# An FFN's second product as three f16 products split by GpSimd, and an inverse transform with its table stationary in column tiles

### Which function is being tuned?

```python
def _L1_attn_ref(x, theta_attn, phi_ffn, w1, b1, w2, b2, gamma1, beta1, gamma2, beta2):
    attn = _quantum_attn(x, theta_attn)
    x1 = _layernorm(x + attn, gamma1, beta1)
    q = _quantum_ffn(x1, phi_ffn)                              # 8 numbers per token
    h = jax.nn.relu(jnp.einsum('bsq,fq->bsf', q, w1) + b1)     # 2048 per token
    ffn = jnp.einsum('bsf,ef->bse', h, w2) + b2                # 128 per token
    return _layernorm(x1 + ffn, gamma2, beta2)
...
    U_plus = jnp.fft.irfft(Vf[None, :, :, None] * Uf_p[:, :, None, :], n=n, axis=1)[:, :sl]
...
t = t + _L1_attn_ref(_ln_t(t), ...)
t = t + _L1_ffn_ref(_ln_t(t), ...)      # the filter; its inverse transform ends the kernel
```

### What was edited?

In the strip stage the Relu writes fp32 into a ring of four tiles, and GpSimd splits each into two f16 halves (`hhi`, `hlo`). The second product is then the sum of three f16 products: `hhi*w2hi + hhi*w2lo + hlo*w2hi`. The weights are scaled by the largest absolute values of w1, b1 and w2, found in the weight preparation, and VectorE takes the scale back where it reads the sum. GpSimd's window copies move to the middle of the step before. In the last stage the table is the stationary operand: four products of 32 stationary and 512 moving columns write to four column tiles of one bank, ScalarE copies the bank, TensorE transposes it in four pieces, and VectorE adds it in one instruction instead of four.

```diff
@@ load_token_weights
+            pe.wait_ge(mx_ready, 1)
+            pe.transpose(ps[1][0:2, 0, :], mx[:], ident[:]).then_inc(w2t, 1)
+            pe.wait_ge(mx_ready, 2)
+            pe.matmul(ps[2][:, 0, 0:2], ones[:], mdiag[:], start=True, stop=True).then_inc(w2t, 1)
...
+            ch.then(v.tensor_reduce(mx[:, 0:1], w1_in[:].rearrange("p k q -> p (k q)"), AX.X, ALU.max,
+                                    apply_absolute_value=True))
+            v.tensor_reduce(mx[:, 1:2], w2_in[:].rearrange("p k f -> p (k f)"), AX.X, ALU.max,
+                            apply_absolute_value=True).then_inc(mx_ready, 1)
...
+            ch.link(v.tensor_scalar(w1_in[:], w1_in[:], gain[:, 1, 0:1], None, ALU.mult))
             three_parts(v, ch, w1_in[:], [t[:] for t in rest], [t[:] for t in part])
...
             for n in range(4):
-                v.tensor_copy(tok["w2T"][:, 4 * n:4 * n + 4, :], ps[4 + n][:]).then_inc(done, 1)
+                at = slice(4 * n, 4 * n + 4)
+                ch.link(v.tensor_scalar(tok["w2hi"][:, at, :], ps[4 + n][:], gain[:, 1, 1:2], None, ALU.mult))
+                v.scalar_tensor_tensor(out=tok["w2lo"][:, at, :], in0=ps[4 + n][:], scalar=gain[:, 1, 1:2],
+                                       in1=tok["w2hi"][:, at, :], op0=ALU.mult, op1=ALU.subtract).then_inc(done, 1)
@@ strips
-        h = sb("st_h", [P, FT, STOK])
+        hr = [sb(f"st_hr{n}", [P, STOK]) for n in range(4)]
+        hhi, hlo = sb("st_hhi", [P, FT, STOK], F16), sb("st_hlo", [P, FT, STOK], F16)
@@ pe_output
-            pe.wait_ge(S[("relu_even", "relu_odd")[f % 2]], 8 * k + f // 2 + 1)
+            pe.wait_ge(S["h_split"], 2 * (FT * k + f + 1))
             for r in range(NPAIR):
-                mm = pe.matmul(psF[:, r * P:(r + 1) * P], h[:, f, r * P:(r + 1) * P], tok["w2T"][:, f, :],
-                               start=(f == 0 and r == 0), stop=(f == FT - 1), skip_group_check=True)
+                cols = slice(r * P, (r + 1) * P)
+                for n, (hp, wp) in enumerate(((hhi, "w2hi"), (hhi, "w2lo"), (hlo, "w2hi"))):
+                    mm = pe.matmul(psF[:, cols], hp[:, f, cols], tok[wp][:, f, :], start=(f == 0 and r == 0 and n == 0),
+                                   stop=(f == FT - 1 and n == 2), skip_group_check=True)
@@ act_relu
-            if u == 0 and n == 0:
-                wait(act, "ffn_done", k)
-            act.activation(h[:, 2 * u + n, :], psH[:], ACT.Relu).then_inc(S[("relu_even", "relu_odd")[n]], 1)
+            wait(act, "h_split", 2 * (FT * k + 2 * u + n - 3))
+            act.activation(hr[(2 * u + n) % 4][:], psH[:], ACT.Relu).then_inc(S[("relu_even", "relu_odd")[n]], 1)
@@ dve_fin1
-            v.tensor_tensor(flat(y), psF[:], flat(x1b), ALU.add).then_inc(S["ffn_read"], 1)
+            v.scalar_tensor_tensor(out=flat(y), in0=psF[:], scalar=tok["fgain"][:, 0:1], in1=flat(x1b),
+                                   op0=ALU.mult, op1=ALU.add).then_inc(S["ffn_read"], 1)
@@ pool_step
-            if att:
-                pool_windows(pool, i)
...
+            if ffn:
+                pool_split(pool, i - 2, 0, FT // 2)
+            if more:
+                pool_windows(pool, i + 1)
+            if ffn:
+                pool_split(pool, i - 2, FT // 2, FT)
+
+        def pool_split(pool, k, a, z):
+            if a == 0:
+                wait(pool, "ffn_done", k)
+            for f in range(a, z):
+                pool.wait_ge(S[("relu_even", "relu_odd")[f % 2]], 8 * k + f // 2 + 1)
+                pool.tensor_tensor(pool_cell[:], one_cell[:], one_cell[:], ALU.mult)
+                pool.tensor_copy(hhi[:, f, :], hr[f % 4][:]).then_inc(S["h_split"], 1)
+                pool.wait_ge(S["h_split"], 2 * (FT * k + f) + 1)
+                pool.tensor_tensor(hlo[:, f, :], hr[f % 4][:], hhi[:, f, :], ALU.subtract).then_inc(S["h_split"], 1)
@@ spectral_inverse
-        SUB, NBUF, NBANK = 4, 6, 8
+        SUB, NBUF, NBANK = 4, 6, 3
...
         @block.tensor
+            def turn(n):
+                pe.wait_ge(copied, n + 1)
+                if n >= NBANK:
+                    pe.wait_ge(added, n - NBANK + 1)
+                for b in range(B):
+                    mm = pe.transpose(psC[n % NBANK][:, P * b:P * b + P], rowmaj[n % NBANK][:, P * b:P * b + P], ident[:])
+                mm.then_inc(turned, 1)
...
-                for b in range(B):
-                    for s in range(SUB):
-                        at = NBIN * (SUB * b + s)
-                        mm = pe.matmul(ps[n % NBANK][:, at:at + NBIN], yt[n % NBUF][0:rows[g], s, P * b:P * b + P],
-                                       f2[0:rows[g], g, 2 * (SUB * c + s) + q, :], start=(b == 0 and s == 0), stop=False,
-                                       skip_group_check=True)
+                for s in range(SUB):
+                    mm = pe.matmul(psR[n % NBANK][NBIN * s:NBIN * s + NBIN], f2[0:rows[g], g, 2 * (SUB * c + s) + q, :],
+                                   yt[n % NBUF][0:rows[g], s, :], start=True, stop=True)
                 mm.then_inc(done, 1)
+                if n:
+                    turn(n - 1)
+            turn(len(jobs) - 1)
+        @block.scalar
+                act.copy(rowmaj[n % NBANK][:], psR[n % NBANK][:]).then_inc(copied, 1)
         @block.vector
-                for b in range(B):
-                    part = view[:, q, b, NBIN * (1 - g):NBIN * (2 - g), SUB * c:SUB * c + SUB]
-                    ins = v.tensor_tensor(part, ps[n % NBANK][:, SUB * NBIN * b:SUB * NBIN * (b + 1)]
-                                          .rearrange("e (n a) -> e a n", n=SUB), part, ALU.add)
-                ins.then_inc(added, 1)
+                part = view[:, q, :, NBIN * (1 - g):NBIN * (2 - g), SUB * c:SUB * c + SUB]
+                v.tensor_tensor(part, psC[n % NBANK][:].rearrange("e (b n a) -> e b a n", b=B, n=SUB), part, ALU.add)\
+                    .then_inc(added, 1)
```

More of the change, by code:

```diff
@@ L39 @@
 U_SCALE = 1024.0
+H_SCALE = 2048.0
+W2_SCALE = 1024.0
+W_TINY = 1.0e-18
 TWO_PI = 2.0 * math.pi
@@ L312, in load_token_weights @@
         th = ctx.enter_context(nc.sbuf_tensor("tw_th", [P, NQB], F32))
+        mx = ctx.enter_context(nc.sbuf_tensor("tw_mx", [P, 2], F32))
+        mrow = ctx.enter_context(nc.sbuf_tensor("tw_mrow", [2, 1], F32))
+        mdiag = ctx.enter_context(nc.sbuf_tensor("tw_mdiag", [2, 2], F32))
+        ones = ctx.enter_context(nc.sbuf_tensor("tw_ones", [2, P], F32))
+        gain = ctx.enter_context(nc.sbuf_tensor("tw_gain", [P, 2, 2], F32))
         ps = [ctx.enter_context(nc.psum_tensor(f"tw_ps{n}", [P, 4, P], F32)) for n in range(8)]
-        rows_in, w1_s, w2_s, b1_s, b1t, split, stacked, w1t, w2t, done = (
+        rows_in, w1_s, w2_s, b1_s, b1t, split, stacked, w1t, w2t, done, mx_ready = (
             ctx.enter_context(nc.semaphore("tw_" + n))
-            for n in ("rows_in", "w1_in", "w2_in", "b1_in", "b1t", "split", "stacked", "w1t", "w2t", "done"))
+            for n in ("rows_in", "w1_in", "w2_in", "b1_in", "b1t", "split", "stacked", "w1t", "w2t", "done", "mx_ready"))
         block = ctx.enter_context(nc.Block())
@@ L347, in _ @@
             v.wait_ge(b1t, 1)
+            ch.then(v.memset(ones[:], 1.0))
             ch.link(v.tensor_copy(w1_in[:, :, NQB], ps[0][:, 0, 0:FT]))
+            v.wait_ge(w2_s, 16)
+            ch.then(v.tensor_reduce(mx[:, 0:1], w1_in[:].rearrange("p k q -> p (k q)"), AX.X, ALU.max,
+                                    apply_absolute_value=True))
+            v.tensor_reduce(mx[:, 1:2], w2_in[:].rearrange("p k f -> p (k f)"), AX.X, ALU.max,
+                            apply_absolute_value=True).then_inc(mx_ready, 1)
+            v.wait_ge(mx_ready, 1)
+            ch.wait()
+            v.wait_ge(w2t, 2)
+            ch.link(v.tensor_reduce(mrow[:], ps[1][0:2, 0, :], AX.X, ALU.max))
+            ch.link(v.tensor_scalar(mrow[:], mrow[:], W_TINY, None, ALU.max))
+            v.tensor_scalar(mdiag[:], ident[0:2, 0:2], mrow[:, 0:1], None, ALU.mult).then_inc(mx_ready, 1)
+            v.wait_ge(w2t, 3)
+            ch.link(v.tensor_copy(gain[:, 0, :], ps[2][:, 0, 0:2]))
+            ch.link(v.reciprocal(gain[:, 1, :], gain[:, 0, :]))
+            ch.then(v.tensor_scalar(gain[:, 1, 0:1], gain[:, 1, 0:1], H_SCALE / (NQB + 1), None, ALU.mult))
+            ch.then(v.tensor_scalar(gain[:, 1, 1:2], gain[:, 1, 1:2], W2_SCALE, None, ALU.mult))
+            ch.then(v.tensor_scalar(tok["fgain"][:], gain[:, 0, 0:1], gain[:, 0, 1:2],
+                                    (NQB + 1) / (H_SCALE * W2_SCALE), ALU.mult, ALU.mult))
+            ch.wait()
+            ch.link(v.tensor_scalar(w1_in[:], w1_in[:], gain[:, 1, 0:1], None, ALU.mult))
             three_parts(v, ch, w1_in[:], [t[:] for t in rest], [t[:] for t in part])
@@ L419, in strips @@
         qstack = sb("st_qstack", [P, NPAIR, NST, NQB + 1], BF16)
-        cell, one_cell = sb("st_cell", [P, 1]), sb("st_one", [P, 1])
-        h = sb("st_h", [P, FT, STOK])
```

(55 more changed lines are left out.)

### What does the profiler show before the change?

The page is one execution under the profiler, slowest core; times in us unless marked ns, Lnnn a source line. Parts: engine busy times, 40 slices in busy tenths (PEclk is TensorE's granted clock), DMA queues, the critical chain, the costliest instruction groups (busy, mean ns, idle before and its releaser), DMA issues. The chain is left out here.

```text
span 4812.8 us, 149078 instructions
## 1 busy us (share of the span) xinstructions
PE 3879.7 (81%) x60937; PEld 3000.9 (62%) x60937; DVE 3017.3 (63%) x9964; ACT 2326.4 (48%) x5096; POOL 437.5 (9%) x644
## 2 busy tenths in 40 slices
PE   0798888888888889888885224699999799897798
PEld 0566666666766667666664212477777577665598
DVE  4366676776776777777674443477777677665511
ACT  0345545454454554554541112477777577665500
POOL 1000100101001010010001000111111111111000
PEclk9678898897898888888886557799999999998855
DMA  7100000000000000000002347433333433434364
GB/s 274 32 14 16 18 16 19 20 16 18 16 22 18 16 20 20 16 18 16 21 7 86 57 105 219 89 75 75 75 74 73 89 75 72 82 79 89 84 193 141
DMA packets 262344, 296.58 MB, mean 62 GB/s; under 512 B 129917, under 2 KB 196109, under 8 KB 256325
## 3 DMA queue, kind: packets, MB, share of 16 engines
q1 hardware_dynamic: 261777, 289.42, 23.5%
q0 software_dynamic: 32, 0.00, 0.0%
HBM read 155.85 MB, written 133.52 MB: 60 GB/s over the span
## 5 line engine op out<-in xcount | busy, mean ns | idle before, releaser
L1719 DVE COPY cm_W<-cm_ring 128x512 f32<-128x512 f32 x1472 | 956.9, 693 | 293.9 <-PE cm_ring L1588 280.6
L1678 ACT COPY cm_W<-cm_ring 128x512 f32<-128x512 f32 x1472 | 934.9, 701 | 328.7 <-PE cm_ring L1588 327.8
L1608 PE MATMUL cm_Zp<-cm_W,cm_X 128*16 128x128 f32 x23552 | 816.2, 276 | 23.8 <-issue 23.0
L1608 PEld LDWEIGHTS cm_Zp<-cm_W,cm_X 128*16 128x16 f32 x23552 | 583.0, 97 | 122.2 <-issue 39.4
L606 PE MATMUL st_psF<-k_w2T,st_h 128*128 128x128 f32 x4096 | 594.0, 295 | 0.0
L546 PE MATMUL st_psT<-k_ident,st_Pr 128*98 128x128 f32 x2048 | 389.6, 322 | 245.4 <-ACT st_Pr L666 155.2
L666 ACT ACTIVATE st_Pr<-st_Sm,st_nmax 128x196 f32<-128x196 f32 x1024 | 455.8, 447 | 255.7 <-DVE st_nmax L762 254.9
L1588 PE MATMUL cm_ring<-cm_V,cm_M 54*128 54x128 f16 x11776 | 512.1, 220 | 72.6 <-DMA cm_M<-mrows 47.4
L606 PEld LDWEIGHTS st_psF<-k_w2T,st_h 128*128 128x128 f32 x4096 | 522.1, 203 | 77.7 <-issue 76.9
L1588 PEld LDWEIGHTS cm_ring<-cm_V,cm_M 54*128 54x128 f16 x11776 | 347.4, 95 | 266.5 <-issue 218.0
L546 PEld LDWEIGHTS st_psT<-k_ident,st_Pr 128*98 128x98 f32 x2048 | 252.1, 147 | 372.5 <-ACT st_Pr L666 220.0
(11 more groups left out here) (289 smaller groups left out, 4763.9 us busy)
## 6 DMA issues: line engine op xcount, KB each, us to landing
st_strip<-xn_strips SPq DMA_DIRECT2D x32, 746.0 KB, 4.2
cm_Y<-y_bins SPq DMA_DIRECT2D x46, 512.0 KB, 4.0
zd<-cm_Zs SPq DMA_DIRECT2D x184, 128.0 KB, 4.0
cm_Zt<-zd SPq DMA_DIRECT2D x46, 512.0 KB, 3.6
yinv<-cm_Yi SPq DMA_DIRECT2D x46, 512.0 KB, 3.0
xn_strips<-pr_xpad SPq DMA_DIRECT2D x32, 490.0 KB, 9.9
cm_M<-mrows SPq DMA_DIRECT2D x48, 288.0 KB
y_bins<-fw_y SPq DMA_DIRECT2D x32, 384.0 KB
```

Of the source, the lines that this page charges most:

```text
L1608: mm = pe.matmul(Zp[32 * j:32 * j + 16, s // 4, P * (s % 4):P * (s % 4) + P], X[unit % 2][:, n, r, 1 - w:3 - w].rearrange("d v s b -> d (v ...
L1678: act.copy(w_part(r, 2 * k + n, 1), ring[n][:, 1, :].rearrange("d (s c) -> d c s", c=2 * BINS))\
L1719: v.tensor_copy(w_part(r, 2 * k + n, 0), ring[n][:, 0, :].rearrange("d (s c) -> d c s", c=2 * BINS))\
```

### How fast was the old version?

| | |
|---|---|
| time, median of 3 runs | 4804.03 us (4789.08 to 4808.61) |
| the profiled execution, its time / its span | 4814.52 us / 4812.8 us |
| busy: TensorE / weight loads / VectorE / ScalarE / GpSimd | 3879.7 / 3000.9 / 3017.3 / 2326.4 / 437.5 us |
| mean granted TensorE clock | 0.839 |
| FFN's second product (L606), first to last start | 304.1 to 2583.5 us |
| last stage | from 4561.7 us to the end |

### What was expected?

In-order TensorE was taken to pace the strips, and transfers to bound the new last stage. The last stage was to save 75 us and the strips, after GpSimd's drain and weight scaling, net 15 us: 4715 us, range 4630 to 4800.

### Faster or slower?

Change in run time: +7.7%.

The kernel became slower: 5172.8 us median (5161.71 to 5180.16) beside 4805.65 us for the kernel before (four runs), ratio 1.077 with a 95% interval of 1.0737 to 1.0803. The profiled execution has a span of 5176.0 us, 363 us more than before.

What follows compares the result with a forecast made beforehand.

Steps and rivals of the forecast that it cites:

- The last stage: Last stage: about 3.2 us per job lies below the transfers, so it becomes transfer-bound, about 175 us, 75 us less.
- The step that failed first: Strip stage: GpSimd's split pays 31 us per strip, off the path in the steady loop.
- The rival that the prediction named: Strips: GpSimd's split takes twice as long, holds Relu buffers, adds 5 us per step, about 4900 us; slower by over 0.5%: 0.09.
- The step that failed second: Strips, second product: 18.6 us becomes 12.5 to 15; of 4 to 6 us freed, 1 to 2 stay, 45 us in all.
- some to go back as a lower granted clock: Strips: part of the 4 to 6 us freed per strip is lost to a lower TensorE clock; no separate size given.
- The weight scaling: Weight preparation before the strips: scaling the weights adds about 10 us.
- The drain of the last two steps: End of the strip stage: GpSimd paces the FFN in the two draining steps, about 20 us more.
- The prediction's share of 84% for TensorE in the strips: Strip stage: TensorE is busy 84% of a step of about 70 us and, being in order, sets the pace.

### Why was the prediction wrong?

**The main cause.** All that stands ahead of the last stage became about 440 us longer, while the new last stage gained 77 us. Two effects make the loss, and each was measured alone against the kernel with only the new last stage (4743 us, a granted clock of 0.86 in the strips). GpSimd's split, put beside the unchanged fp32 products with nobody reading its halves, holds up VectorE and brings the kernel to 5209 us: 465 us, at a clock of 0.73. The three f16 products, without any split, bring it to 4925 us: 182 us, at a clock of 0.72. Most of both is TensorE running slower: beside the split its busy time grew by 327 us for the same instructions and its waits before transposes and scores by 118 us; with the f16 products alone its busy time grew by 172 us and these waits not at all. Both together give 5173 us, 430 us, at a clock of 0.70. They do not add up; that both work through the same clock fits this, but was not tested. Seen from the changed kernel, taking the split away gives back 247 us.

**The last stage was right.** The forecast was that 6.8 us of weight loads and narrow products per job become about 3.2 us, that the transfers then set the pace, and that the stage goes from about 253 to 175 us, 75 us less. The stage went from 251.1 to 174.3 us, the DMA share from 0.59 to 0.88, and with this half alone the kernel took 4743 us beside 4822. Its busiest groups afterwards, from the groups by line of the last stage of the kernel after:

```profile
L1871 PE MATMUL iv_psR<-iv_y,iv_f 88*32 88x512 f32 (+1 forms) x256 | 61.9, 1061 | 69.1 <-DMA iv_y<-yinv 69.1
L1862 PE MATMUL iv_psC<-k_ident,iv_r 128*128 128x128 f32 x128 | 35.4, 434 | 0.0
```

(61.9 + 35.4) / 32 = 3.0 us per job, and TensorE now waits for the loads.

**The step that failed first: GpSimd's 31 us per strip "off the path in the steady loop".** The price of the split itself was nearly right: 0.62 + 1.21 + 0.24 us for each slice, where 0.62 + 1.04 + 0.25 had been counted. What the step left out is what these instructions do to VectorE. A VectorE instruction with two inputs in SBUF that starts inside one of GpSimd's stands still until that one ends: 1.01 us in place of 0.16. VectorE's cumulative products went from 277 to 457 ns each, and its busy time over the run from 3017 to 3398 us, 12 us per strip. VectorE stands on the path in every sub-step (maxima, then ScalarE's exponentials, then TensorE's transposes), so the delay is passed on: TensorE's waits before the scores went from 7 to 76 us and those before the transposes from 245 to 338 us, and its clock fell. The rival that the prediction named, a split that itself becomes twice as slow and holds the Relu tiles, gave the right sign (it was priced at 4900 us) by the wrong road: GpSimd's subtraction took 1.21 us, not twice 1.04, TensorE's products waited for it 8 us in all, and with the rounding to f16 alone, and the same hand-over, the kernel took 4946 us (one execution), only 21 us more than with no split.

**The step that failed second: 4 to 6 us freed per strip by the f16 products, "some to go back as a lower granted clock".** At full clock the products are as short as was hoped: twelve of them pass in about 0.7 us, where the eight fp32 instructions took 1.1 us. I took 4 to 6 us per step as freed and let 1 to 2 us of it stay. But at the clock that they were granted the f16 products keep TensorE busy for 566 us with no split and 598 us in the changed kernel, the fp32 products for 594 us: next to nothing was freed. And the other work paid for the clock too, so that with the f16 products alone the step became 5.7 us longer (182 us / 32). In a step in which TensorE waits for VectorE and ScalarE again and again, up to 2.7 us at a time, shorter work between the waits let the granted clock fall from 0.86 to 0.72, and then everything that TensorE does in that stretch, transposes, scores and values too, takes up to twice as long: 1.09 us for four transposes that take 0.64. That it is the amount of work and not f16 was shown by two runs: adding two more f16 products per slice brought the clock back to 0.86 and made the kernel faster (4882 beside 4925 us, where the fp32 form stands at 4743), and leaving out seven of the sixteen slices of the fp32 product lowered it to 0.72 and made the kernel slower (ratio to the kernel before 1.008 beside 0.983). The Trainium skill, page "TensorE: Matmul & The Clock Gate", section "HAM oscillation — how this bites in real kernels", tells of a related case, a kernel whose products are shorter than the waits for loads between them and start each time at the slow clock, which is half of the fast one. The trace agrees that the clock falls behind waits, as those four transposes show; but here the waits were for other engines, and with the f16 products alone TensorE was busy for 977 of 1090 us.

**Small terms.** The weight scaling cost about 11 us (forecast 10). The drain of the last two steps cost 27 us where 20 were forecast for GpSimd pacing the FFN there, but that is luck in part: beside the fp32 products, where no product waits for GpSimd, the split made the drain 24 us longer too. The prediction's share of 84% for TensorE in the strips came from a row that reaches 67 us beyond them; from 1400 to 2500 us it is 973 of 1100 us, 88%.

What stays open: why the two effects overlap as much as they do (465 + 182 is 647 us, and 430 were lost; a part is that beside the split the fp32 products keep TensorE busy for 758 us and the f16 products for 598, so once the clock is low the shorter form does save), why the rounding alone, which holds VectorE up for 119 us in sum, costs only 21 us, and why five products, at nearly the old clock, still stand 138 us above the fp32 form. For the last, a wait of 82 us at the turns of the loop, put down to nothing by the profile, is the only trace.

### What carries over to other kernels?

Before work is moved to an idle GpSimd, look at what VectorE does in SBUF in the same stretch: what counts is where GpSimd's instructions fall on VectorE's chain, not GpSimd's own load: here rounding and subtraction cost 465 us with nobody waiting for them, and the rounding alone some 21 us. Where TensorE runs in bursts between waits for other engines, price a faster product at both clock levels; time saved in a burst can lower the clock for all that TensorE does around it, and the granted clock of the stretch, not the busy share, shows it. Two independent halves of a change are worth timing apart: here one was worth 77 us and was hidden by the other.

### What did the runs show of the hardware that was not expected?

- VectorE is held by GpSimd for the rest of the running instruction, even for work on four numbers: 1.01 us in place of 0.16, ending within 0.03 us of GpSimd's. VectorE's maxima, which read PSUM (357 and 356 ns), were not touched, nor were its statistics with one SBUF input (278 ns before and after).
- TensorE can be 90% busy at a granted clock of 0.72 (976.5 of 1090 us with the f16 products alone), so a high busy share does not tell the clock.
- A faster form of a product can free nothing: 6144 f16 products at the granted clock of the strips were busy for 598 us, the fp32 form for 594 us.
- More work can shorten a kernel: 128 more products per strip on the f16 form, 44 us less.
- With five f16 products per slice, the longest inner code, TensorE stood for 82 us at the turns of the loop, with "issue" as the only reason given.
